# A two-layer attention and recurrence kernel on eight cores: divided bias sums, the drive's weight in two steps, values of four key tiles back to back

## The chip, the cores and the metric

The kernel is one program on the 8 cores of a Trainium2 chip. Cores 0 to 3 lie on one die, cores 4 to 7 on the other. Nothing is exchanged between cores. The metric is the device time of the slowest core in microseconds (us). TensorE is called PE in the rows, its weight loads PEld, VectorE DVE, ScalarE ACT, GpSimd POOL (in the text also Pool), and SyncE, which issues the DMAs here, SP.

## The reference, cut to what matters

Layer 0 is a cross-attention block with a feed-forward: `q = LN(x) @ Wq.T`, `kv = LN(ctx) @ Wkv.T`, 16 heads of 32 features, softmax, then

```
x = q_x + out @ Wo.T + bo
x = x + silu(x @ W1.T + b1) @ W2.T + b2
```

Layer 1 is a second cross-attention (8 heads of 64, the same context with another normalization) and then a recurrence with a state of 64:

```
x = residual + mha(LN(x), LN(ctx))
U = (LN(x) @ W_in.T + b_in) @ Bmat
s = silu(s @ A.T) + u_t            # over the 1024 tokens
x = x + states @ Cmat + mod        # mod from the mean of ctxb, @ W_prog.T
```

There are 2 batches of 1024 query tokens and 2048 context tokens, 512 features, a hidden width of 2048, all in float32.

## The kernel before, in words

**Tiling.** Each core takes 270 query tokens (TQ = 270, in 3 tiles of 90) of one batch and all 2048 context tokens of it (16 key tiles of 128, 4 blocks of 512). Features lie in 4 groups of 128 (KC = 4). A float32 product is made of float32r parts: each operand is split in a high part (rounded, mostly on ACT) and a low part (the rest, mostly on DVE), and three matmuls, high by high, low by high and high by low, are summed in PSUM.

**Stages.** `main` (L2563 and on) lists seven stages: the context (k and v of both layers and q of layer 0), the attention of layer 0 with its projection, the feed-forward, the queries of layer 1, the attention of layer 1 with its projection, the drive of the recurrence, and the steps with the output. Between two stages `meet` (L2577) is a barrier of all engines, and POOL clears semaphores. If the core's recurrence could not be cut in pieces a general path runs behind a check at the end; it does not run here.

**Context.** `groups` is an ordered list of (weight, block, feature group), each 12 matmuls on PE (L813). Tables keyed by a group say what else is done there: `beta_at` (the product of a weight's summed rows with ones, L759, that gives the bias which the normalization's shift makes), `high_at` and `low_at` (splitting of the next weight), `norm_at` (DVE normalizes a block's tokens, L633), `turn_at` (PE transposes them, L773). Before each `beta_at` product POOL scales the raw weight's four pieces (L207) and adds them up (L212), as listed in `gpsimd`, in the order root(1), K0, root(0), V0, K1, root(2), V1. Fillers (`keep_warm`, two records of L118 a call, products that nobody reads) stand at K0's third group (12 calls) and before K1's bias product (10 calls).

**Attention of layer 0.** `Attend` takes 4 heads a block: 4 blocks of 16 units, a unit being one key tile. PE makes scores of a unit (L1592), ACT the exponentials in two halves of 540 columns (L1460) into one of 4 buffers, PE the values (L1564). The column sums of the exponentials are kept by POOL for the first 540 columns (L1485) and by DVE for the other 540 in PSUM (L1531). A buffer comes free when PE, POOL and DVE are done with it. In the last block DVE also splits the projection's weight in 8 pieces (L1630, L1633), in the first 8 units. After the last unit come the split of w1's first piece (L1769, L1753), the reciprocals (L1508), the normalization (L1493) and the low part (L1512); the projection (L1659) runs with a filler of 7 calls before its last feature group.

**Feed-forward.** Before its first product (L1862) stand the split of w2's first piece on POOL (L1753), of the tokens on ACT and DVE (L1830), and 10 calls of filler on PE.

**Attention of layer 1.** First each head pair's maxima over all keys are taken for the shift of the exponent: small products (L1206), a fold on DVE (L1180, L1184) through a ring of 3, transposes (L1212), a row (L1216), and a DMA of that row into the queries (L1050). For the first pair of heads this stands ahead of the scores; for the others the steps are spread over the block before. Then for 4 blocks of 16 key tiles and 2 heads: scores (L1320), exponentials (L1139) into 4 buffers, column sums on POOL (L1169), and the values (L1275) of 2 key tiles at a time, 8 matmuls. Beside the first maxima `InputProduct` multiplies Bmat by W_in on PE (L2166, L2169); it loads W_in (1 MB), Bmat (128 KB) and A.T (16 KB) ahead of the keys, values and queries on SP's queue.

**Drive and steps.** `Drive`, a kind of `Normalize`, takes that product by [I | A.T] on PE (L2209), splits it (L1931, L1936), makes the mean (L2013), a filler of 10 calls, the product with the centred tokens (L2027), the variance (L2032), the bias (L2220, L2221), two fillers (7 and 12 calls) around the spread of the reciprocal deviation (L2006). Behind a barrier 24 serial steps follow, each one a product (L2338) and a silu (L2328), with filler between. `GiveOut` then adds and splits the states (L2461 to L2468), makes the output product (L2480, L2481), adds it up (L2472) and stores it, while a check of the pieces (L2302 to L2314) runs on DVE.

## Time and profile before

| | |
|---|---|
| device time, three runs | 658.64, 662.34, 661.54; median 661.54 us |
| the profiled execution's own time | 659.68 us |
| its span, core 3, the slowest | 657.9 us |
| spans of the 8 cores | 641.9 to 657.9 us |
| busy in the span | PE 614.2 (93%), DVE 366.9, POOL 258.4, ACT 245.9 us |
| DMA | 89.26 MB, mean 136 GB/s |

The span is the time from the first to the last instruction of one core; the time of a run is a little longer. A line of a timeline gives the start, the time in us, the engine, the line of the kernel, the operation, what it writes and reads, how many instructions were put together, and in brackets how long the engine was idle before and what released it. Matmuls overlap, so each shows a longer time than the distance to the next. The granted clock is a share of TensorE's full speed, 2.4 GHz; the lower level, 1.2 GHz, reads as 0.50.

### The profile page before, as it was taken

To read this page: it belongs to the slowest core of one execution; us is meant where nothing else is said; L and a number is where in the kernel's file an instruction comes from. 1 tells how busy PE (TensorE), PEld (TensorE's weight loads), DVE (VectorE), ACT (ScalarE), POOL (GpSimd) and SP (SyncE) were. 2 spreads that over 40 slices of the span, in tenths; PEclk is the share of its full clock that TensorE was granted. 3 is DMA by queue.
4 is the path that set the end of the run, shared out by engine and by line. 5 is a ranking of instruction groups with operands and counts; after the bars stand their busy time and mean duration, and the time that the engine had idled before them with its cause. 6 is when DMAs were issued, how large, how long until landed. Compare 5 with 4: busy or idle time off the path is not lost.

```text
span 657.9 us, 10319 instructions; the slowest of 8 cores (641.9 to 657.9 us)
## 1 busy us (share of the span) xinstructions
PE 614.2 (93%) x3749; PEld 454.0 (69%) x3749; DVE 366.9 (56%) x598; ACT 245.9 (37%) x511; POOL 258.4 (39%) x216
## 2 busy tenths in 40 slices
PE   7998999999999999999999979999879999999894
PEld 6887767677767767665555459998737666667773
DVE  4864854674567456525767763473744575724302
ACT  2531321112112211158788736651114445443210
POOL 1644310000002304139888852551326787751300
PEclk9887888888899999999999898998978999999955
DMA  8657325282623395459870306697299473000001
GB/s 227 193 164 177 130 64 177 80 229 65 208 65 144 120 253 171 158 132 253 212 223 3 129 1 211 214 229 186 95 230 205 107 190 129 1 2 9 1 1 37
DMA packets 50164, 89.26 MB, mean 136 GB/s; under 512 B 5135, under 2 KB 25743, under 8 KB 46429
## 3 DMA queue, kind: packets, MB, share of 16 engines
q1 hardware_dynamic: 50109, 88.55, 48.1%
q8 instruction: 31, 0.51, 0.3%
q14 instruction: 24, 0.20, 0.1%
HBM read 60.58 MB, written 27.93 MB: 135 GB/s over the span
## 4 chain that ended last, share of the span: by engine, by line
PE 70%; DVE 10%; DMA 5%; ACT 4%; issue 3%; POOL 3%; PEld 1%; POOLq 1%; SPq 1%; ACTq 0%; PEldq 0%; DVEq 0%
PE ctx_acc L813 26%; PE attend_scores L1592 7%; PE att_outs L1275 5%; PE att_scores L1320 5%; PE attend_outs L1564 5%; PE ctx_top_ps L551 3%; PE att_small L1206 3%; PE recur_given L118 2%; DMA ffn_raw<-w2T 2%; POOL ffn_w_lo L1753 2%; PE recur_z L2338 1%; DVE ctx_fold L578 1%; DMA ctx_w_raw<-wkv0T 1%; PE ctx_turned L773 1%; PE ffn_y L1875 1%
## 5 line engine op out<-in xcount | busy, mean ns | idle before, releaser
L578 DVE TENSOR_TENSOR ctx_fold<-ctx_fold,ctx_top_ps 128x1080 f32<-128x1080 f32 x60 | 76.5, 1275 | 32.1 <-PE ctx_top_ps L551 32.1
L1485 POOL TENSOR_TENSOR att_sums<-att_sums,att_probs 128x540 f32<-128x540 f32 x56 | 76.3, 1363 | 9.5 <-ACT att_probs L1460 2.2
L1460 ACT ACTIVATE att_probs<-attend_scores 128x540 f32<-128x540 f32 x128 | 72.7, 620 | 18.3 <-PE attend_scores L1592 16.6
L1169 POOL TENSOR_TENSOR att_sums<-att_sums,att_probs 128x540 f32<-128x540 f32 x48 | 64.4, 1343 | 20.1 <-ACT att_probs L1139 16.6
L1592 PEld LDWEIGHTS attend_scores<-att_q_stack,att_k_stack 97*128 97x128 f32 x256 | 37.2, 190 | 36.5 <-ACT att_probs L1460 34.2
L1139 ACT ACTIVATE att_probs<-att_scores 128x270 f32<-128x270 f32 x116 | 43.5, 399 | 45.2 <-PE att_scores L1320 44.1
L1531 DVE TENSOR_TENSOR attend_added<-attend_added,att_probs 128x540 f32<-128x540 f32 x60 | 43.6, 727 | 29.6 <-ACT att_probs L1460 29.0
L1592 PE MATMUL attend_scores<-att_q_stack,att_k_stack 97*128 97x270 f32 x256 | 56.3, 330 | 3.4 <-ACT att_probs L1460 3.1
L1184 DVE TENSOR_TENSOR att_fold<-att_fold,att_small 128x270 f32<-128x270 f32 x120 | 45.1, 430 | 25.5 <-PE att_small L1206 25.4
L813 PE MATMUL ctx_acc<-ctx_w_hi,ctx_x_hi 128*128 128x512 f32 x128 | 58.0, 453 | 1.1 <-DVE ctx_out_lo L665 1.1
L813 PE MATMUL ctx_acc<-ctx_x_hi,ctx_w_hi 128*128 128x512 f32 x128 | 57.5, 449 | 0.0
L813 PE MATMUL ctx_acc<-ctx_x_lo,ctx_w_hi 128*128 128x512 f32 x128 | 53.6, 418 | 0.0
L813 PE MATMUL ctx_acc<-ctx_x_hi,ctx_w_lo 128*128 128x512 f32 x128 | 53.5, 418 | 0.0
L813 PE MATMUL ctx_acc<-ctx_w_hi,ctx_x_lo 128*128 128x512 f32 x128 | 52.8, 412 | 0.0
L813 PE MATMUL ctx_acc<-ctx_w_lo,ctx_x_hi 128*128 128x512 f32 x128 | 52.7, 412 | 0.0
L512 POOL TENSOR_SCALAR ctx_var_eps<-ctx_mv 128x4 f32<-128x4 f32 (+1 forms) x5 | 1.1, 229 | 130.8 <-DVE ctx_mv L626 130.7
L731 ACT ACTIVATE ctx_out_rows<-ctx_acc 128x512 f32<-128x512 f32 x32 | 19.2, 599 | 83.3 <-PE ctx_acc L813 83.3
L1320 PE MATMUL att_scores<-att_q_stack,att_k_stack 128*128 128x270 f32 x232 | 47.0, 304 | 2.3 <-DMA att_q_stack<-att_top_row 2.3
L1564 PE MATMUL attend_outs<-att_probs,att_v 128*32 128x270 f32 x512 | 43.2, 410 | 0.4 <-ACT att_probs L1460 0.4
L1206 PE MATMUL att_small<-att_q_stack,att_k_stack 128*128 128x270 f32 x128 | 40.1, 355 | 2.9 <-DVE att_fold L1184 1.8
L1320 PEld LDWEIGHTS att_scores<-att_q_stack,att_k_stack 128*128 128x128 f32 x232 | 36.6, 198 | 5.9 <-issue 5.7
L1206 PEld LDWEIGHTS att_small<-att_q_stack,att_k_stack 128*128 128x128 f32 x128 | 24.8, 202 | 18.7 <-DVE att_fold L1184 10.0
(271 smaller groups left out, 1234.3 us busy)
## 6 DMA issues: line engine op xcount, KB each, us to landing
v<-ctx_out_rows SPq DMA_DIRECT2D x32, 256.0 KB, 2.5
k_lo<-ctx_out_lo SPq DMA_DIRECT2D x32, 256.0 KB, 2.2
att_v<-v SPq DMA_DIRECT2D x8, 1024.0 KB, 11.2
att_k_stack<-k_hi SPq DMA_DIRECT2D x16, 512.0 KB, 10.5
att_k_stack<-k_hi SPq DMA_DIRECT2D x22, 256.0 KB, 7.4
k_hi<-ctx_keys SPq DMA_DIRECT2D x16, 256.0 KB, 3.1
k_hi<-ctx_out_hi SPq DMA_DIRECT2D x16, 256.0 KB, 2.1
ffn_raw<-w1T SPq DMA_DIRECT2D x4, 1024.0 KB, 6.0
```

The costliest lines, as they stand in the source:

```text
L578: dve.tensor_tensor(fold, fold, full, ALU.max).then_inc(self.top_free, 1)
L813: ins = pe.matmul(self.acc[j % self.BANKS][:, 0:size], lhsT, rhs, start=(step == 0), stop=(step == 3 * KC - 1))
L1139: act.activation(self.probs[:, U % self.NBUF, h * TQ:(h + 1) * TQ], self.scores_bank(NH * U + h), ACT.Exp, scale=layer.scale).then_inc(sel ...
L1169: pool.tensor_tensor(acc, old, self.probs[:, (KT * n + u) % self.NBUF, :], ALU.add).then_inc(self.pooled, 1)
L1184: dve.tensor_tensor(fold, fold, bank[:, 0:TQ], ALU.max).then_inc(self.small_free, 1)
L1206: ins = pe.matmul(bank[:, 0:TQ], self.k_st[self.slot(g, h)][0][0:rows, kt * P:(kt + 1) * P], self.q_st[g][0][0:rows, h, :], start=True, st ...
L1320: ins = pe.matmul(self.scores_bank(X), k_st[s][0:rows, u * P:(u + 1) * P], q_st[s][0:rows, h, :], start=(s == 0), stop=(s == len(layer.sta ...
L1460: act.activation(out, self.scores[(self.HALVES * U + i) % 2], ACT.Exp, scale=self.layer.scale).then_inc(self.probs_ready, 1)
L1485: pool.tensor_tensor(acc, old, self.probs[:, U % self.NBUF, 0:half], ALU.add).then_inc(self.pooled, 1)
L1531: dve.tensor_tensor(self.added, self.added, new, ALU.add).then_inc(self.folded, 1)
L1564: ins = pe.matmul(self.outs[h * HD:(h + 1) * HD, 0:TQ], self.v_sb[:, n % 2, kt, h * HD:(h + 1) * HD], new[:, h * TQ:(h + 1) * TQ], start=( ...
L1592: ins = pe.matmul(self.scores[X % 2][:, h % PAIR, :], self.keys_of(NH * n + h)[0:self.ROW + 1, u * P:(u + 1) * P], self.q_st[n][0][0:self. ...
```

## The change

Part by part:

1. Context. K0's bias product is made before the last group of V0 instead of before the second of K0; V1's one group later, at V0's next block. K1's weight is split one group earlier. The query tokens are normalized one group earlier, and POOL waits for this normalization before V0's sum, and for the next block's before V1's sum. The 12 calls of filler at K0's third group go; at K1's bias product 10 calls become 4.
2. Attention of layer 0. POOL sums 432 of 1080 columns, DVE 648. The high and low parts of an output come a unit later. The pieces of the projection's weight are split in units 44 to 51 instead of 48 to 55. The w1 split comes behind the reciprocals and the low part on DVE.
3. The tokens of the feed-forward are split in the projection, each feature group as it is added; the feed-forward's 10 calls of filler go; each of its two weights has its own semaphore.
4. InputProduct. Instead of Bmat by W_in first, Bmat by [I | A.T] is made (4 products beside the first maxima, 128 KB and 16 KB loaded). W_in is loaded later, during the scores, into the room of a spent key slot, and 16 products of 128 by 128 by 128 (two records each) in the drive finish the weight, in two halves.
5. Drive. The mean comes first, the variance before the main product, tokens are split before the weight; fillers of (10, 12) calls become (0, 20).
6. Attention of layer 1. Values of 4 key tiles back to back (2 in the end of the last block), 6 buffers of exponentials instead of 4, one head's maxima 3 tiles ahead of the other's, the shift's row after the first head's scores.
7. Output. The states are added and split in three lots, steps 0 to 3, 3 to 6 and 6 to 8 of the last run, so that two lots lie beside the steps; the check's comparison stands before the last additions.

The diff, cut to its core:

```diff
-        self.beta_at = {at((K0, 1, 1)): K0, at((Q, 0, 1)): V0, at((K1, 1, 1)): K1, at((K0, 2, 1)): V1}
-
-        self.high_at = {at((V0, 1, 0)): K0, at((V0, 1, 2)): Q, at((Q, 0, 0)): K1, at((K1, 1, 1)): V1}
-        self.low_at = {at((V0, 1, 0)): K0, at((V0, 1, 3)): Q, at((Q, 0, 1)): K1, at((K1, 1, 2)): V1}
+        self.beta_at = {at((V0, 1, 3)): K0, at((Q, 0, 1)): V0, at((K1, 1, 1)): K1, at((V0, 2, 0)): V1}
+
+        self.high_at = {at((V0, 1, 0)): K0, at((V0, 1, 2)): Q, at((K0, 1, 3)): K1, at((K1, 1, 1)): V1}
+        self.low_at = {at((V0, 1, 0)): K0, at((V0, 1, 3)): Q, at((Q, 0, 0)): K1, at((K1, 1, 2)): V1}
...
-        self.norm_at = {at((K0, 1, 1)): 0}
+        self.norm_at = {at((K0, 1, 0)): 0}
...
+        pool.wait_ge(self.norm_done, self.tiles_before(0) + NQT)
         sum_beta(V0)
...
+        pool.wait_ge(self.norm_done, self.tiles_before(2) + RT)
         sum_beta(V1)
...
-                keep_warm(pe, K, self.top_ps[:, TB:2 * TB], 10)
+                keep_warm(pe, K, self.top_ps[:, TB:2 * TB], 4)
...
-                    if n == K0 and m == 2:
-                        keep_warm(pe, K, self.top_ps[:, TB:2 * TB], 12)
...
+        self.nbuf, self.lot = (4, 2) if self.nh > 2 else (6, 4)
...
+            first, second = ([("max", h, kt) for kt in range(KT)] for h in range(2))
+            self.steps = first[:self.AHEAD]
+            for kt in range(self.AHEAD, KT):
+                self.steps += [first[kt], second[kt - self.AHEAD]]
+            self.steps += [second[-self.AHEAD], ("turn", 0, 0)] + second[1 - self.AHEAD:] + [("turn", 1, 0), ("shift", 0, 0)]
...
+                if self.beside is not None and before is None:
+                    self.beside.load_last(sp, self.last_loaded)
...
-                    for x in steps[h:h + 1]:
+                    for x in steps[h:h + 1] if u != self.SHIFT_UNIT else steps[h - 1:h] if h else []:
...
-                    if h == layer.values_after[n == KC - 1] and U > layer.lag and (U - layer.lag) % 2:
-                        for V in (U - layer.lag - 1, U - layer.lag):
+                    lot = 2 if n == KC - 1 and u > layer.lag else layer.lot
+                    if h == layer.values_after[n == KC - 1] and U > layer.lag and (U - layer.lag) % lot == lot - 1:
+                        for V in range(U - layer.lag - lot + 1, U - layer.lag + 1):
...
+    POOL_COLS = 432
+    FOLD = (RT * TQ - POOL_COLS) // 2
...
-        pieces = [(stage, i) for stage in self.late for i in range(stage.PIECES)]
+        pieces = {KT * (KC - 1) - KC + i: i for i in range(2 * KC)}
...
-        self.following.split_first(dve)
         for step in range(CHUNKS):
             reciprocal(KC - 1, step)
         self.normalize(dve, KC - 1)
         keep_low(KC - 1)
+        self.following.split_first(dve)
...
+            if m and self.gives_tokens(before):
+                self.following.low_tokens(dve, m - 1)
...
-        keep_warm(pe, self.K, self.spare, 10)
...
-    def multiply(self, pe, piece):
-
-        if piece == 0:
-            pe.wait_ge(self.loaded, 48)
-        if piece < KC:
-            pe.matmul(self.wbt_ps[0:S, :], self.bmat[:, piece, :], self.w_in[:, piece, :], start=(piece == 0), stop=(piece == KC - 1))
-            return
-        for oc in range(KC):
-            ins = pe.matmul(self.bb_ps[0:S, 0:1], self.bmat[:, oc, :], self.K.col("b_in", oc), start=(oc == 0), stop=(oc == KC - 1))
-        ins.then_inc(self.multiplied, 1)
+    def load_last(self, sp, loaded):
+        sp.dma_start(self.w_in[:, :, :], self.A["w_in"].rearrange("(c p) i -> p c i", p=P)).then_inc(loaded, 16)
+
+    def multiply(self, pe, kc):
+
+        if kc == 0:
+            pe.wait_ge(self.loaded, 32)
+            pe.wait_ge(self.laid, 1)
+        ins = pe.matmul(self.both_ps[:, kc * P:(kc + 1) * P], self.bmat[:, kc * P:(kc + 1) * P], self.side, start=True, stop=True)
+        if kc == KC - 1:
+            ins.then_inc(self.multiplied, 1)
...
-    FILL = (10, 12)
+    FILL = (0, 20)
...
+    def make_weights(self, pe, before):
+        if before is None:
+            pe.wait_ge(self.in_loaded, 16)
+            for i in range(KC):
+                for kc in range(KC):
+                    ins = pe.matmul(self.prep[i // 2][:, i % 2, :], self.product.w_in[:, kc, i * P:(i + 1) * P],
+                                    self.product.both[:, kc, :], start=(kc == 0), stop=(kc == KC - 1))
+                if i % 2:
+                    ins.then_inc(self.w_loaded, 1)
...
+    LOTS = ((0, 3), (3, REST), (REST, SL))
...
+        for i, (a, b) in enumerate(self.LOTS):
+            if before is None:
+                dve.wait_ge(self.recurrence.h_done, (RUNS - 1) * SL + b)
+            ins = dve.tensor_tensor(by_step(self.states)[:, a:b], K.hist[0:S, a + 1:b + 1, 0:FULL],
+                                    K.drive[0:S, a + 1:b + 1, 0:FULL], ALU.add)
```

## Rows read from the trace of the kernel before

A row of a stretch reads: from:to, its length, then busy us (and records) of PE, PEld, DVE, ACT and POOL, the granted clock, the DMA share, GB/s.

**Rows 1.** The cores: time from first to last instruction, mean granted clock.

```profile
core 2: 655.3 us, clock 0.912
core 3: 657.9 us, clock 0.902
```

**Rows 2.** Core 3 by stretch: busy of five engines, clock, DMA share, GB/s.

```profile
286.00:382.00 96.00, 92.30 (x792) 48.15 (x792) 63.91 (x91) 75.84 (x138) 81.72 (x60) 0.98 0.59 157
470.30:494.00 23.70, 17.71 (x55) 8.99 (x55) 13.20 (x35) 2.16 (x4) 7.40 (x7) 0.75 0.88 223
494.00:592.60 98.60, 94.67 (x651) 67.92 (x653) 54.65 (x125) 49.22 (x136) 71.14 (x54) 0.97 0.44 106
620.60:646.00 25.40, 25.33 (x95) 18.04 (x96) 0.00 (x0) 5.40 (x25) 2.99 (x4) 0.53 0.00 1
```

**Rows 3.** Timeline, POOL, context: start us, us, engine, line, operation, count.

```profile
26.38 5.11 POOL L212 TENSOR_TENSOR ctx_w_raw<-ctx_w_raw 128x512 f32<-128x512 f32 x3
58.40 4.09 POOL L212 TENSOR_TENSOR ctx_w_raw<-ctx_w_raw 128x512 f32<-128x512 f32 x3
```

**Rows 4.** The timeline of DVE, context stage.

```profile
9.95 1.91 DVE L633 TENSOR_SCALAR ctx_x_in<-ctx_x_in,ctx_mv,ctx_rstd 128x512 f32<-128x512 f32 x4 [1.48 <-POOL ctx_rstd L514]
35.40 5.72 DVE L633 TENSOR_SCALAR ctx_x_q<-ctx_x_q,ctx_mv,ctx_rstd 90x512 f32<-90x512 f32 x3
78.63 4.42 DVE L633 TENSOR_SCALAR ctx_x_in<-ctx_x_in,ctx_mv,ctx_rstd 128x512 f32<-128x512 f32 x4
```

**Rows 5.** The timeline of PE, context stage.

```profile
26.24 0.43 PE L813 MATMUL ctx_acc<-ctx_w_hi,ctx_x_hi 128*128 128x512 f32 x1
38.33 3.38 PE L118 MATMUL ctx_top_ps<-kept_ident 128*128 128x128 f32 x24
62.54 4.16 PE L118 MATMUL ctx_top_ps<-kept_ident 128*128 128x128 f32 x20 [2.20 <-POOL ctx_w_raw L212]
83.76 0.55 PE L813 MATMUL ctx_acc<-ctx_w_hi,ctx_x_hi 128*128 128x512 f32 x1 [1.05 <-DVE ctx_out_lo L665]
```

**Rows 6.** The costliest groups on the page; attention of layer 0.

```profile
L1485 POOL TENSOR_TENSOR att_sums<-att_sums,att_probs 128x540 f32<-128x540 f32 x56 | 76.3, 1363 | 9.5 <-ACT att_probs L1460 2.2
L1531 DVE TENSOR_TENSOR attend_added<-attend_added,att_probs 128x540 f32<-128x540 f32 x60 | 43.6, 727 | 29.6 <-ACT att_probs L1460 29.0
```

**Rows 7.** The timeline of POOL in the first block of that attention.

```profile
291.19 20.62 POOL L1485 TENSOR_TENSOR att_sums<-att_sums,att_probs 128x540 f32<-128x540 f32 x14
```

**Rows 8.** POOL and PE between the first projection and the feed-forward.

```profile
389.85 4.97 POOL L1753 TENSOR_TENSOR ffn_w_lo<-ffn_raw,ffn_w_hi 128x512 fp32r<-128x512 f32 x4 [7.72 <-ACT ffn_w_hi L1783]
394.94 4.64 PE L118 MATMUL ffn_spare<-kept_ident 128*128 128x128 f32 x20 [3.40 <-POOLq L2577]
```

**Rows 9.** PE ahead of the scores of layer 1: core 3, then core 2.

```profile
482.13 1.97 PE L2166 MATMUL input_wbt_ps<-input_w_in,kept_x 128*64 128x512 f32 x2 [2.54 <-DMA kept_x<-aT]
494.09 2.14 PE L1320 MATMUL att_scores<-att_q_stack,att_k_stack 128*128 128x270 f32 x8 [2.30 <-DMA att_q_stack<-att_top_row]
...
501.00 2.14 PE L1320 MATMUL att_scores<-att_q_stack,att_k_stack 128*128 128x270 f32 x8 [2.26 <-DMA att_q_stack<-att_top_row]
```

**Rows 10.** The timeline of PE in the second block of layer 1.

```profile
521.30 1.13 PE L1275 MATMUL att_outs<-att_probs,att_v 128*64 128x270 f32 x8
522.36 0.39 PE L1206 MATMUL att_small<-att_q_stack,att_k_stack 128*128 128x270 f32 x1
```

**Rows 11.** The timeline of PE in the drive.

```profile
602.86 1.16 PE L2209 MATMUL drive_prep_ps<-kept_x 64*128 64x128 f32 x8 [0.72 <-DVEq L2577]
606.47 2.50 PE L118 MATMUL drive_rstd_ps<-kept_ident 128*128 128x128 f32 x20 [0.43 <-DVE drive_w_lo L1936]
616.27 2.88 PE L118 MATMUL drive_mean_ps<-kept_ident 128*128 128x128 f32 x24
```

**Rows 12.** Core 2 over its 24 steps, by stretch, columns as in rows 2.

```profile
627.30:643.00 15.70, 15.66 (x95) 11.45 (x95) 0.00 (x0) 5.27 (x24) 2.99 (x4) 1.00 0.00 1
```

**Rows 13.** The timeline of DVE after the steps.

```profile
646.16 0.62 DVE L2461 TENSOR_TENSOR give_states<-kept_hist,kept_drive 64x264 f32<-64x264 f32 x1 [25.66 <-ACT kept_hist L2328]
```

More of the change, by code:

```diff
@@ L1962, in vector @@
         K, x = self.K, self.source(before)
-        if not self.ahead(before):
-            for kc in range(KC):
-                self.split_low(dve, kc)
         dve.wait_ge(self.mean_done, 1)
@@ L1973, in vector @@
                               ALU.subtract).then_inc(self.x_split, 1)
+        if not self.ahead(before):
+            for kc in range(KC):
+                self.split_low(dve, kc)
         ident = K.ident[0:MQ, 0:MQ].unsqueeze(1).broadcast_to([MQ, NQT, MQ])
```

252 lines of the change are left out of this document (155 added, 97 removed).

## The prediction

> **What bounds the kernel now.** I read the cores first: 2 and 3 are the late ones, with the lowest mean clock, so what counts is what reaches both [rows 1]. Then core 3 by stretch [rows 2]: TensorE (PE) is busy in 92.3 of 96.0 us of layer 0's attention and 94.7 of 98.6 us of layer 1's scores. It bounds both, but idles 3.7 and 3.9 us. The stretch in between, 470.3 to 494.0, is another kind: PE busy 17.7 of 23.7 us, clock 0.75, DMA share 0.88. The 24 serial steps take 25.4 us at clock 0.53 on core 3, but 15.7 us at clock 1.00 on core 2 [rows 2, 12]. Last, the timelines around each edit.
>
> The sum is made on core 3 of the profiled execution: span 657.9, its own time 659.68, so 1.8 outside the span; it lies 1.9 us under the median of the three runs, 661.54.
>
> **1. Context: the bias sums. −3.3 us.** The product for K0's bias moves two groups ahead, to before the group that starts at 26.24 [rows 5]. Its weights are summed on Pool; the three last adds of that sum begin at 26.38 and take 5.11 us beside VectorE (DVE), while the same three take 4.09 at 58.40 [rows 3]. Since DVE's next weight split is now queued behind this bias, Pool has the second price or a little less and ends near 30.1: PE stands 3.9 us where it did not before. What goes is the 24 filler matmuls at 38.33, 3.38 us including the wait for the three query tiles that they cover [rows 5]. Those tiles take 5.72 us on DVE beside Pool's sum, against 1.91 for four alone [rows 4]; with the sum divided they are ready before PE asks. Net +0.6.
> K1: the 20 filler records at 62.54 take 4.16 us, 0.208 each, after a wait of 2.20 for Pool [rows 5]. Keep_warm goes from 10 calls to 4, so 12 records fewer: −2.5. Its split is moved one group ahead, but ScalarE does it before it empties a bank, and Pool starts behind DVE's low part, so I count nothing there; it could take up to the 2.2 us of that wait.
> V1: four tiles take 4.42 us beside Pool's sum [rows 4] and PE then waits 1.05 us at 83.76 for what DVE does next [rows 5], and about 0.4 a little later. Pool's sum now waits for these tiles: −1.4. It then ends some 3 us later, and the product that needs it is moved on by as much or more, to V1's next block.
> Bounds: −7 (the wait at K1 also goes) to +2 (K0's stall whole and no gain at V1).
>
> *A rule to weigh.* VectorE's normalization took 1.91 us for four tiles alone and 5.72 for three beside Pool [rows 4]. The Trainium skill, "SBUF — State Buffer", section "SBUF: two separate sides", says that VectorE and GpSimd share a port pair, held by one of them for a whole instruction. By that rule a full Pool add is paid at each of the three tiles, and the division returns all of it; by the rows alone it might be a share only. The sum is the same, since PE sees the end of the waiting and no more.
>
> **2. Attention of layer 0. −4.0.** Pool adds 540 columns in 1363 ns [rows 6], one each 1.47 us (20.62 / 14) with no idle between [rows 7], while PE needs about 1.39 a unit (15 units of the first block, 22.2 us by the same timeline, hold 0.1 for starting). So Pool falls behind, the four probability buffers run full and PE waits for ScalarE that waits for Pool. With 432 columns Pool takes about 1.07; DVE, at 727 ns for 540, goes to about 0.84 for 648 [rows 6] and stays under 1.39, except where the out0 weight's pieces stand beside it (0.4 to 0.9 each), now in units 44 to 51. PE's idle in the stretch is 3.7 us and the clock's 0.98 is another 1.9 [rows 2], 5.6 in all; start and end keep 1.6 of it. Bounds: −5.6 to 0 (DVE's chain with pieces, reciprocals and longer adds takes Pool's place). If DVE's cover is gone, a late unit costs what it costs now in the last block.
>
> **3. Into the feed-forward. −1.7.** Pool's low part of w2 starts at 389.85 and takes 4.97 [rows 8], so the barrier stays where it is or comes 0.4 us later; tokens are split on ScalarE and DVE beside the projection and hidden by it. The 20 fillers, 4.64 us at 0.23 each, go [rows 8]; but they also covered the token split (about 2.2 us of them) and brought the clock up, so the first products now run at the lower level. I take it that they lose what the fillers took beyond their price at full clock, 20 × (0.23 − 0.12) = 2.2 [rows 8, 11], and 0.7 more for the later barrier: 4.64 − 2.9 = 1.7. Bounds −3.5 to +1.
>
> **4. Ahead of layer 1's scores. −4.8.** PE waits at its 25th small product for aT, which lands behind the 1 MB of w_in, till 482.13; then come w_in's products [rows 9]. Without w_in's 1 MB and its four wide products the maxima's chain would end near 484.6. But the row that shifts the queries goes by DMA behind the rest of the loads. The stretch moves 223 GB/s at share 0.88 [rows 2]: 1.05 MB less end 4.7 us earlier. So scores start near 489.3 instead of 494.09. Core 2 stands 25.8 us in this stretch and starts scores at 501.00 [rows 9], and may gain 6.8. Bounds −7.5 to −3. The new order of the maxima is itself worth nothing where DMA ends last.
>
> **5. Scores of layer 1. −3.0.** Eight value matmuls of two tiles start 0.13 us apart, 1.06 in all, and the next small product then takes 0.39 instead of 0.29 [rows 10]; at entry about the same again. With four tiles back to back 13 of the turns go, 0.23 us each. Behind the 16 matmuls (2.1 us) ScalarE and DVE run dry and then have eight small folds to do at 0.43 against PE's 0.39, which the three rings take up. Bounds −6 to +1.
>
> **6. Drive. +1.8.** The 8 products of 1.16 us and the wait behind them go, and the 20 fillers of 2.50 [rows 11]; the 32 records of the new second step, 128 wide as the fillers are at 0.12 us (2.88 / 24) [rows 11], cost 3.8: even. The second filler grows from 12 to 20 calls, 16 records at 0.12: +1.9, on the path, as the barrier stands behind it. Bounds 0 to +4 (w_in's 1 MB, loaded late, is hidden by 100 us of scores with a DMA share of 0.44 [rows 2]).
>
> **7. GiveOut. −0.8.** Of the four DVE steps that begin with 0.62 us for 264 columns [rows 13], 1.4 us in all, only the last quarter is left behind the steps. Bounds −1.2 to 0.
>
> Sum −3.3 −4.0 −1.7 −4.8 −3.0 +1.8 −0.8 = −15.8; 659.68 − 15.8 = 643.9 for the profile and, 1.9 above it, **645.8** for the median.
>
> **The rivals.**
> *A, steps at full clock on every late core.* Core 3 would save 25.4 − 15.7 = 9.7 us more [rows 2, 12]; core 2, already there, becomes the last: 655.3 + 1.8 − 15.8 + 1.9, less 2 for its front, 641. The longer filler speaks for it; a wait of 1.5 us between it and the first step, in which the clock of core 3 fell before, speaks against.
> *B, core 2 loses it.* Same terms, its steps cold: 641 + 9.7 = 651.
> *C, gains do not add.* What is gained in 4 and 5 is taken back since DMA ends last and DVE's folds bind the lots of four: −15.8 + 7.8 gives 653.6.
> *D, slower: the clock falls for want of fillers.* The place is the context behind K0's new stall of 3.9 us with no filler in it, and the start of the feed-forward. Fillers at the lower level took 0.208, those at the higher 0.120 [rows 5, 11]: a stretch in which the clock is down costs 0.73 of its length at full clock. To undo 15.8 and add 3.3 takes 26 us of such work on the latest core, so it decides only if the clock stays down for half a block of attention or eight groups of the context. Against it: today's stall at 62.54 cost a few us of low clock, not more. Time: 665.
> The wait for aT ended with PE at clock 0.75 over the stretch [rows 2]. The Trainium skill, "TensorE: Matmul & The Clock Gate", section "HAM oscillation — how this bites in real kernels", says that PE waits between bursts bring the lower clock back and that each following burst then starts cold. By this rule both removals in 1 and 3 are paid back in part, and the earlier aT in 4 earns more; that is rival D and the lower end of term 4.
> *E, the reorder does less than it says.* The divided sums leave DVE's chain as it was (terms 1 and 2 at zero): 645.8 + 7.3 = 653.
>
> **Chances.** Forecast 0.45 (own range 641 to 650), A 0.15, B 0.13, C 0.10, E 0.10, D 0.07. The range leaves out D and the far ends of A: 634 to 656. Half a per cent is 3.3 us, which this kernel's times just tell from nothing: faster is under 658.2, 0.89; same 0.06; slower 0.05.
>
> **What would show it.** 1: Pool's K0 adds end near 30, PE idles nearly 4 us before a group of V0 and no filler stands at 38; L633 takes under 2 us each time. 2: unit pace 1.39 in every block, no PE waits for ScalarE at the tenth unit. 3: no L118 ahead of the first feed-forward product. 4: the small products run through without a wait for aT, and the wait before the first score is longer than 2.3 us and ends by DMA. 5: value matmuls x16, 25.0 us a block instead of 26.0. 6: 40 filler records before the steps. 7: one short set of DVE steps after the last silu. The forecast falls if a stretch of clock 0.5 stands in the attention, if the lots of four make PE wait for ScalarE or DVE, or if core 2's steps take 25 us.

## The result, and the profile after

The changed kernel takes 651.62 us (median of 4 executions, 649.5 to 653.38) against 660.5 for the kernel before, timed beside it; the ratio of the times is 0.9861, interval 0.9817 to 0.9905. Forecast were 645.8 us and a range of 634 to 656: faster it is, by 8.9 us and not by 15.8. Some executions are disturbed on the cores of a die, with a lower granted clock and a longer time: the ratios and intervals of this document leave them out, the medians take all executions.

The cores come first again. The view is that of [rows 1], for the changed kernel: time from first to last instruction and mean granted clock.

```profile
core 0: 634.6 us, clock 0.941
...
core 3: 646.4 us, clock 0.927
...
core 5: 651.5 us, clock 0.917
```

The latest core is another one, on the other die. Stretch by stretch, from the records of every core in one profiled execution of each kernel (us). A stretch runs from the first PE record of a stage to that of the next; the second projection starts at the end of the last value product, the end at that of the last step's product:

| stretch | core 3 before | core 3 after | core 5 before | core 5 after | median of 8 before | after | term of the sum |
|---|---|---|---|---|---|---|---|
| context | 286.0 | 270.5 | 273.4 | 270.9 | 274.8 | 270.2 | −3.3 |
| attention, layer 0 | 97.3 | 93.2 | 98.5 | 109.1 | 98.6 | 93.2 | −4.0 |
| first projection | 15.9 | 13.8 | 13.9 | 13.8 | 14.6 | 13.8 | −1.7 with the next |
| feed-forward | 51.7 | 59.1 | 62.1 | 54.2 | 52.2 | 55.1 | |
| queries of layer 1 | 19.4 | 18.1 | 18.1 | 18.1 | 19.6 | 18.9 | 0 |
| ahead of the scores | 23.8 | 20.6 | 25.0 | 20.6 | 23.6 | 20.5 | −4.8 |
| scores, layer 1 | 100.9 | 105.5 | 100.1 | 107.9 | 101.0 | 107.9 | −3.0 |
| second projection | 7.8 | 7.9 | 7.8 | 7.9 | 7.8 | 7.9 | 0 |
| drive | 17.8 | 19.1 | 17.8 | 19.2 | 17.8 | 19.1 | +1.8 |
| 24 steps | 25.3 | 24.7 | 15.7 | 15.7 | 25.0 | 15.7 | 0 |
| end | 12.0 | 13.8 | 12.1 | 14.2 | 12.0 | 14.1 | −0.8 |

Without the steps, the medians fall by about 1 us in all: what the context, the attention and the stretch ahead of the scores brought, the scores, the feed-forward, the drive and the end took back. Core 3 gained more: in the profiled execution of before, cores 2 and 3 ran some 150 us of their context at a granted clock of 0.81, and it took 286.0 and 288.2 us there, 273.4 to 275.7 on the other six. That made these two the latest, and the sum of the prediction stands on one of them. No core of the changed kernel's profiled execution shows it; runs 1 and 3 show it again, on two cores each, so it is not the change that took it away. The steps took 15.7 us on five cores of eight instead of two; that is a matter of its own, below.

**Context.** Timelines of POOL, PE and DVE on core 3, which answer to [rows 3 to 5] (start us, us, engine, line, operation, count):

```profile
26.33 4.09 POOL L213 TENSOR_TENSOR ctx_w_raw<-ctx_w_raw 128x512 f32<-128x512 f32 x3
...
30.47 1.87 PE L767 MATMUL ctx_top_ps<-kept_ones,ctx_w_raw 128*128 128x1 f32 x8 [3.29 <-POOL ctx_w_raw L213]
...
33.63 0.63 PE L819 MATMUL ctx_acc<-ctx_w_hi,ctx_x_hi 128*128 128x512 f32 x1
...
64.36 1.05 PE L118 MATMUL ctx_top_ps<-kept_ident 128*128 128x128 f32 x8
...
34.99 1.45 DVE L638 TENSOR_SCALAR ctx_x_q<-ctx_x_q,ctx_mv,ctx_rstd 90x512 f32<-90x512 f32 x3
```

K0's new stall is there, 3.29 us for 3.9 worked out; three tiles take 1.45 us instead of 5.72; and at K1 the fillers start without a wait and at full clock, 0.13 us a record instead of 0.208. Behind the new stall the clock reads 0.50 for 3.4 or 6.8 us on every core, as it did on none before: the products there take 0.63 us, those ahead of the stall 0.39.

**Attention of layer 0.** The page's groups, as in [rows 6]:

```profile
L1509 POOL TENSOR_TENSOR att_sums<-att_sums,att_probs 128x432 f32<-128x432 f32 x56 | 64.2, 1146 | 27.8 <-ACT att_probs L1484 26.3
...
L1555 DVE TENSOR_TENSOR attend_added<-attend_added,att_probs 128x648 f32<-128x648 f32 x60 | 50.3, 838 | 36.2 <-ACT att_probs L1484 35.6
```

Core 3 over the whole stretch, with the columns of [rows 2]:

```profile
270.50:363.70 93.20, 91.11 (x800) 48.23 (x800) 69.37 (x91) 75.72 (x138) 68.79 (x60) 1.00 0.63 162
```

POOL now idles 27.8 us, nearly all for ScalarE, and PE is busy in 91.1 of 93.2 us. The longer DVE add costs 838 ns as worked out (0.84). The first block of 16 units takes 22.3 us in both kernels, 1.39 a unit: POOL's lag of 0.08 us a unit reaches PE only in the later blocks (the last took 28.2 us on core 3, now 25.5).

**Into the feed-forward.** The timeline of DVE and of PE on core 0, where [rows 8] stood:

```profile
367.02 2.50 DVE L1812 CAST ffn_w_hi<-ffn_raw 128x512 fp32r<-128x512 f32 x4
369.45 2.48 DVE L1796 TENSOR_TENSOR ffn_w_lo<-ffn_raw,ffn_w_hi 128x512 fp32r<-128x512 f32 x4
371.86 0.89 DVE L1673 SCALAR_TENSOR_TENSOR kept_x<-out_acc,kept_cols,kept_x 128x270 f32<-128x270 f32 x2
...
375.48 0.59 PE L1911 MATMUL ffn_z<-ffn_x_hi,ffn_w_hi 128*128 128x270 f32 x1 [6.04 <-DVEq L2682]
```

The split of w1, which now stands behind the low part, keeps the projection's additions waiting until 371.86, and PE idles 6.04 us. The barrier comes 13.8 us after the projection's first product on every core, where the fillers behind it began after 11.1 to 11.6 before. I had looked for POOL at this barrier.

**Scores of layer 1.** The timeline of PE on core 3 where the second block begins, as in [rows 10], then of SP there:

```profile
499.31 0.29 PE L1226 MATMUL att_small<-att_q_stack,att_k_stack 128*128 128x270 f32 x1
501.52 0.79 PE L1340 MATMUL att_scores<-att_q_stack,att_k_stack 128*128 128x270 f32 x2 [1.93 <-issue]
...
503.59 3.87 PE L1295 MATMUL att_outs<-att_probs,att_v 128*64 128x270 f32 x16
...
498.99 0.72 SPq L1067 DMA_DIRECT2D att_q_stack<-att_top_row  x1
```

The row that shifts the queries is issued at 498.99 and the block's first scores begin at 501.52, after 1.93 us in which PE idled. Then 16 value products take 3.87 us, half speed; the clock reads 0.5 from 501.0 to 507.8. The kernel before issued this DMA at 544.23 in the block after, and had 8 value products between it and the scores at 545.71 (timeline of PE, core 3, kernel before):

```profile
544.65 1.13 PE L1275 MATMUL att_outs<-att_probs,att_v 128*64 128x270 f32 x8
545.71 0.52 PE L1320 MATMUL att_scores<-att_q_stack,att_k_stack 128*128 128x270 f32 x2
```

**The end.** The timeline of DVE on core 3, against [rows 13]:

```profile
632.90 0.33 DVE L2551 TENSOR_TENSOR give_states<-kept_hist,kept_drive 64x99 f32<-64x99 f32 x1 [25.08 <-ACT kept_hist L2410]
...
635.66 0.27 DVE L2563 TENSOR_TENSOR give_s_both<-give_states,give_s_both 64x66 fp32r<-64x66 f32 x1
```

The first lot starts after the last silu, not after the 19th: three lots one after another, 3.0 us, where one took 1.4. The code says why: the old wait for all 24 steps still stands ahead of the loop (not shown in the cut diff, where it is an unchanged line).

### The profile page after: what moved, and what is told of

It reads as the page before. It is cut to its first block, busy times and chain, and to the rows that moved or that the text cites. A ratio compares the mean times of both kernels' runs of the same rounds, so it can differ in the third digit from the quotient of the medians.

```text
span 651.5 us, 10260 instructions; the slowest of 8 cores (634.6 to 651.5 us)
## 1 busy us (share of the span) xinstructions
PE 599.1 (92%) x3711; PEld 441.9 (68%) x3711; DVE 363.3 (56%) x606; ACT 246.3 (38%) x511; POOL 246.1 (38%) x216
## 4 chain that ended last, share of the span: by engine, by line
PE 65%; DVE 12%; DMA 5%; issue 4%; ACT 4%; POOL 3%; PEld 2%; SPq 1%; PEldq 1%; DVEq 0%; POOLq 0%; ACTq 0%
PE ctx_acc L819 20%; PE attend_scores L1616 9%; PE attend_outs L1588 7%; PE att_outs L1295 5%; PE att_scores L1340 4%; PE att_small L1226 4%; PE ctx_top_ps L556 3%; PE ffn_y L1924 2%; DVE ctx_fold L583 2%; PE ffn_z L1911 2%; DVE ctx_w_lo L602 2%; DMA ctx_w_raw<-wkv0T 1%; PE recur_given L118 1%; DMA ffn_raw<-w2T 1%; POOL ctx_w_raw L213 1%
## 5 line engine op out<-in xcount | busy, mean ns | idle before, releaser
L1509 POOL TENSOR_TENSOR att_sums<-att_sums,att_probs 128x432 f32<-128x432 f32 x56 | 64.2, 1146 | 27.8 <-ACT att_probs L1484 26.3
L1189 POOL TENSOR_TENSOR att_sums<-att_sums,att_probs 128x540 f32<-128x540 f32 x48 | 67.2, 1400 | 17.7 <-ACT att_probs L1159 13.1
L1555 DVE TENSOR_TENSOR attend_added<-attend_added,att_probs 128x648 f32<-128x648 f32 x60 | 50.3, 838 | 36.2 <-ACT att_probs L1484 35.6
L1616 PEld LDWEIGHTS attend_scores<-att_q_stack,att_k_stack 97*128 97x128 f32 x256 | 43.8, 225 | 38.8 <-ACT att_probs L1484 35.6
L1616 PE MATMUL attend_scores<-att_q_stack,att_k_stack 97*128 97x270 f32 x256 | 62.7, 369 | 0.9 <-ACT att_probs L1484 0.5
L819 PE MATMUL ctx_acc<-ctx_x_hi,ctx_w_hi 128*128 128x512 f32 x128 | 54.1, 422 | 0.0
L819 PE MATMUL ctx_acc<-ctx_w_hi,ctx_x_lo 128*128 128x512 f32 x128 | 51.7, 404 | 0.0
L819 PE MATMUL ctx_acc<-ctx_w_lo,ctx_x_hi 128*128 128x512 f32 x128 | 51.7, 404 | 0.0
L736 ACT ACTIVATE ctx_out_rows<-ctx_acc 128x512 f32<-128x512 f32 x32 | 19.2, 599 | 85.2 <-PE ctx_acc L819 85.2
L1588 PE MATMUL attend_outs<-att_probs,att_v 128*32 128x270 f32 x512 | 50.8, 475 | 0.3 <-ACT att_probs L1484 0.3
L819 PE MATMUL ctx_acc<-ctx_x_lo,ctx_w_hi 128*128 128x512 f32 x128 | 50.4, 394 | 0.0
L819 PE MATMUL ctx_acc<-ctx_x_hi,ctx_w_lo 128*128 128x512 f32 x128 | 50.4, 394 | 0.0
L1295 PE MATMUL att_outs<-att_probs,att_v 128*64 128x270 f32 x256 | 37.1, 432 | 0.0
```

Source lines behind the costliest of these rows:

```text
L819: ins = pe.matmul(self.acc[j % self.BANKS][:, 0:size], lhsT, rhs, start=(step == 0), stop=(step == 3 * KC - 1))
L1189: pool.tensor_tensor(acc, old, self.probs[:, (KT * n + u) % self.NBUF, :], ALU.add).then_inc(self.pooled, 1)
L1295: ins = pe.matmul(self.outs[h * HD:(h + 1) * HD, 0:TQ], self.v_sb[:, n % 2, kt, h * HD:(h + 1) * HD], new[:, h * TQ:(h + 1) * TQ], start=( ...
L1509: pool.tensor_tensor(acc, old, self.probs[:, U % self.NBUF, 0:part], ALU.add).then_inc(self.pooled, 1)
L1555: dve.tensor_tensor(self.added, self.added, new, ALU.add).then_inc(self.folded, 1)
L1588: ins = pe.matmul(self.outs[h * HD:(h + 1) * HD, 0:TQ], self.v_sb[:, n % 2, kt, h * HD:(h + 1) * HD], new[:, h * TQ:(h + 1) * TQ], start=( ...
```

## The experiments

Stretch times below are medians of the 8 cores in one profiled execution of each kernel, and the readings rest on them. Runs 1 to 4 and 6 to 9 have one to three executions each, too few to compare device times: their shortest were 653.89, 651.96, 661.49, 663.78, 652.23, 643.07, 650.8 and 642.86 us. The kernel before, timed beside the runs, took 651 to 662 us in most of its executions.

**1. Lots of two.**

```diff
-        self.nbuf, self.lot = (4, 2) if self.nh > 2 else (6, 4)
+        self.nbuf, self.lot = (4, 2) if self.nh > 2 else (6, 2)
...
-    FILL = (0, 20)
+    FILL = (0, 12)
```

> The changed kernel with values of two key tiles at a time in layer 1 (six buffers and the new order of the maxima stay) and the drive's last filler at 12 calls instead of 20. Stretches are medians of the cores. Scores of layer 1 (first score to last value product; before 101.0 us, changed 107.9). Theory L, the lots of four themselves cost, since ScalarE and DVE run dry behind 16 value products: 101 or less. Theory S, the row that shifts the queries lands late because no lot lies between it and the next block: also about 101 here, since with lots of two one lies at unit 15 again, but then the third run below also comes down. Drive: 19.1 us falls by 16 records of 0.12, to 17.2. Steps: if the longer filler is what kept the clock up (5 of 8 cores took 15.7 us, against 2 of 8 before), at most 3 of 8 do now; if it is chance, any number.

Scores 102.0 instead of 107.9, and no low clock in any block on any core. Drive 17.7, where 17.2 was expected. Steps 15.7 on 7 of 8 cores.

**2. Old order, one wait for the steps, w1 early.**

```diff
-        if NH == 2:
+        if False:
...
-                    for x in steps[h:h + 1] if u != self.SHIFT_UNIT else steps[h - 1:h] if h else []:
+                    for x in steps[h:h + 1]:
...
+        self.following.split_first(dve)
         for step in range(CHUNKS):
...
-        self.following.split_first(dve)
...
-        if before is None:
-            dve.wait_ge(self.recurrence.h_done, RUNS * SL)
```

> The changed kernel with three edits in three stretches. (a) The maxima and the shift row in the order of the kernel before, lots of four kept: theory S says scores stay near 105 to 108 us, as still no lot covers the row; theory O, that the new order costs, says 101. The stretch ahead of the scores (20.5 us) stays if DMA ends last there, and grows by about 1 if the order mattered. (b) The wait for all 24 steps, which stands ahead of the loop over the three lots of the output, is taken away (each lot has its own): the end stretch falls from 14.1 to 11.3 us; a rival, that small DVE instructions are slow as such, says 14. (c) DVE splits w1's first piece ahead of the reciprocals as before: the stretch from the first projection product to the feed-forward's first falls from 13.8 to about 11.5 if DVE's chain sets that barrier; if POOL's split of w2 does, it stays.

(a) 102.4, between the two theories, and of two kinds: 99.9 to 102.5 on five cores, 105.8 to 106.6 on the three whose clock fell at all three block borders (on four of the five it fell at the last alone, on one at none). (b) The end takes 11.6, and 11.3 and 11.2 in runs 3 and 8, which lack the wait too: the wait was the whole of the loss. (c) 13.4, and 11.5 on one core only. DVE's chain sets the barrier in either order: in this trace and in that of the changed kernel, on every core, its last low part of the tokens ends 0.10 us before the feed-forward's first product. Where the split of w1 stands earlier, its low part runs beside POOL's and takes 4.7 us on seven cores; on the core with 11.5 it takes 2.49.

**3. The row under a lot; the feed-forward's fillers back.**

```diff
-        self.SHIFT_UNIT = KT - 2
+        self.SHIFT_UNIT = KT - (3 if NH == 2 else 2)
...
+                    if u == self.SHIFT_UNIT and h == 0:
+                        for x in steps[:1]:
+                            self.product(pe, n + 1, x, self.small)
...
+        keep_warm(pe, self.K, self.spare, 10)   # feed-forward
...
-        if before is None:
-            dve.wait_ge(self.recurrence.h_done, RUNS * SL)
```

> The changed kernel with the shift row made at unit 13, after head 0's scores and ahead of the lot of 16 value products there, instead of at unit 14. Theory S: the DMA lands under the lot, no wait at the next block, no fall of the clock in its train: scores 97 to 99 us. Theory L: 105 or more. Also the feed-forward's 10 calls of filler are back: theory D, that the second weights' DMA gates the stage from the barrier on, says projection and feed-forward together stay at 69 us (13.8 + 55.1 now), with the first products at full clock; theory F, that the lost clock costs, says they fall by 1 to 3. The wait for all steps is taken away as in the second run: end stretch 11.3 us.

Scores 102.7, where theory S said 97 to 99: the falls of the clock are gone but for two, one on each of two cores, not the whole loss. From the starts of the exponentials, a middle block takes 26.9 us here, 26.4 in a block of the changed kernel that kept its clock, 26.0 before: packing the 34 steps into 13 units costs 0.5 more than the wait that it hides. Fillers: projection 17.8 with the feed-forward at 54.6, 72.4 in all instead of 68.9. Taking them out was right, by some 3.5 us; both theories missed, as neither expected a loss. On seven cores the clock did not fall in the feed-forward, and it took 52.1 to 56.3 us there: the low clock at its start is little of its length.

**4. Context undone, POOL at 540 columns.**

```diff
-        self.beta_at = {at((V0, 1, 3)): K0, at((Q, 0, 1)): V0, at((K1, 1, 1)): K1, at((V0, 2, 0)): V1}
+        self.beta_at = {at((K0, 1, 1)): K0, at((Q, 0, 1)): V0, at((K1, 1, 1)): K1, at((K0, 2, 1)): V1}
...
-        pool.wait_ge(self.norm_done, self.tiles_before(0) + NQT)
...
-    POOL_COLS = 432
+    POOL_COLS = 540
```

> The changed kernel with the context's tables, POOL's two waits and its fillers as before, and POOL adding 540 columns again in layer 0's attention. Context goes from 270.2 back to 274.8 us if these edits are its whole gain; if the gain was that no core fell to 0.81 of the clock in that run, it stays at 270. Attention of layer 0: 93.2 back to 97 to 98.6 if POOL's 1.47 us a unit was the bound; if moving the weight's pieces did it, 94 to 95.

Context 277.0, attention 96.6. Both edits are worth about what the table shows: 4.6 to 6.8, and 3.4 of the attention's 5.4. The attention's loss stands in the last block alone: 29.1 us on core 1, 25.5 on core 3 of the changed kernel, with the three blocks ahead of it alike.

**5. Four things undone.** Lots of two, the old order, no wait for all steps, 12 calls: the edits of 1 and of 2 (a), (b).

> The changed kernel with lots of two key tiles, the old order of the maxima and of the row, the one wait for all steps taken away, and 12 calls of last filler in the drive. Scores of layer 1: 101.0 to 101.4 us (the new order cost 0.33 a block and the lots of four more than they gave); end stretch 11.5; drive 17.7. Steps: 15.7 us on most cores, if the place of the clock's fall against the 1.2 us gap decides and 12 calls put it well (7 of 8 cores in the first run with 12, 5, 2, 1 and 2 of 8 with 20); 2 or 3 of 8, if that was chance. Sum against the changed kernel: 6.8 + 2.6 + 1.4, 10.8, and up to 9 more on cores whose steps stay at full clock: 651.6 goes to 641, or 636 if the slowest core profits. Theory C, that a gain on every core is eaten by falls of the clock elsewhere, says 647 or more.

642.14 us, for 641 expected; ratio 0.9741 (0.9675 to 0.9807). Scores 101.2, end 11.8, drive 17.7, each about as expected. The steps took 24.9 to 25.6 on all 8 cores: 12 calls are not what keeps the clock.

**6. The query weights later.** Run 5 with 20 calls again, and this edit:

```diff
             if q == 4 and before is None:
                 self.beside.load(sp)
+            if q == 6 and before is None:
                 self.queries.load(sp)
```

> As the run before but with 20 calls of filler, and the 1 MB of layer 1's query weights loaded two pieces later in the feed-forward. Theory B, DMA binds the feed-forward on the cores that take 58 to 60 us there, as ScalarE waits 9 to 11 us for w2's pieces: the slow cores come down to 54 to 56, the others stay. If the clock's fall at the start is what costs, nothing changes. Steps with 20 calls: about 2 of 8 cores at full clock, if the number of calls matters.

No core's feed-forward exceeds 56.6 us, median 54.0. Over the profiled kernels without the ten filler calls it took more than 57.9 us on 19 of 56 cores with the load in its old place and on none of 32 with this one (57.8 at most). What ScalarE waited for on core 1 around the feed-forward, changed kernel, then this run (view of waits: us, times, longest):

```profile
ACT ffn_w_hi L1845 <- DMA ffn_raw<-w2T: 10.6, 2, 5.4
...
ACT ffn_w_hi L1845 <- DMA ffn_raw<-w1T: 5.5, 2, 3.2
```

```profile
ACT ffn_w_hi L1846 <- DMA ffn_raw<-w2T: 5.1, 2, 3.0
...
ACT ffn_w_hi L1846 <- DMA ffn_raw<-w1T: 2.0, 2, 1.2
```

And 7 of 8 cores ran their steps at full clock with 20 calls, after 5, 2, 1 and 2 of 8 with the same 20 in the changed kernel and in runs 2, 3 and 4: the number of calls does not decide it.

**7. Filler in the first units of layer 0's attention.** Run 5 and this edit:

```diff
+                if U < 2:
+                    keep_warm(pe, K, self.sum_ps, 3)
```

> As the first of these with 3 calls of filler in each of the first two units of layer 0's attention, where PE waits 0.5 us for ScalarE. If that wait starts the falls that made the first block of that attention run at half clock (5 of 32 cores so far, 16 us each), no core has one; with 5 of 32 a single run shows this weakly. Attention of layer 0: 93.2 stays or grows by up to 1. Steps: again mostly 15.7 if 12 calls do it.

No fall there, though this trace does not test it (see the steps, below), attention 93.9, so the filler costs 0.7. Steps 24.7 to 25.4 on all 8.

**8. Filler in the wait for the row.** The changed kernel without the wait for all steps, and this edit:

```diff
+                            if n:
+                                keep_warm(pe, K, self.scores_bank(X), 6)
                             pe.wait_ge(self.shift_loaded, 16 * (n + 1))
```

> The changed kernel with 6 calls of filler (12 records, 1.5 us at full clock) in front of PE's wait for the shift row at the blocks after the first, and the one wait for all steps taken away. Theory S2, that the wait itself costs 1 to 1.3 us a block and the rest of the loss is the clock, which falls since PE idles in it: scores fall from 107.9 to 102 to 103 with no low stretch in the blocks. If the clock falls for another reason (the run of 16 value products), it stays at 105 to 108. End stretch 11.4.

Scores 101.9, with the lots of four and the new order in place. The timeline of PE at the same spot of core 3:

```profile
499.36 1.60 PE L118 MATMUL att_scores<-kept_ident 128*128 128x128 f32 x12
500.84 0.52 PE L1342 MATMUL att_scores<-att_q_stack,att_k_stack 128*128 128x270 f32 x2
...
502.04 2.04 PE L1295 MATMUL att_outs<-att_probs,att_v 128*64 128x270 f32 x16
```

The row is issued at 498.90, so the scores begin 1.9 us after its issue, filler or not. Nothing is faster but the clock: the 16 value products take 2.04 us instead of 3.87, and no block of any core has a low stretch. The idle wait was what brought the clock down, and the clock was 6 of the 6.9 us.

**9. Filler before the steps.** Run 6 with 12 calls in the drive, and this edit:

```diff
+        keep_warm(pe, self.K, self.spare, 5)
         pe.wait_ge(self.step_loaded, 16)
```

> As the run with the query weights later (its four undone edits too), with 12 calls of last filler in the drive and 5 calls behind the barrier, in front of PE's wait for the probes, where PE idled 1.2 to 1.5 us on every core before its first step. In the 80 core records so far the steps ran at full clock or at half by where that wait fell between the moments at which the clock changes. If the wait itself is the cause, all 8 cores take about 15.7 us now, although 12 calls gave 0 of 8 in two of three runs. If the low activity of the steps is the cause, some cores still take 24 to 25. Feed-forward: no core over 57 us, as in that run, if the query weights' MB was what slowed it. Drive 17.7.

Steps 15.7 us on all 8 cores. The timeline of PE on core 3, the changed kernel and then this one:

```profile
602.10 4.66 PE L118 MATMUL drive_mean_ps<-kept_ident 128*128 128x128 f32 x40
607.97 0.30 PE L2420 MATMUL recur_z<-kept_hist,recur_step 128*64 128x62 f32 x2 [1.21 <-DVE kept_hist L2376]
```

```profile
607.57 1.38 PE L118 MATMUL recur_given<-kept_ident 128*128 128x128 f32 x10 [0.37 <-ACTq L2682]
608.88 0.33 PE L2422 MATMUL recur_z<-kept_hist,recur_step 128*64 128x62 f32 x2
```

In the 80 core records before this run PE idled 1.2 to 1.5 us here, and 27 kept the clock. With the wait filled it is 24 of 24, in this and the next two runs. In one trace most cores reach the place at nearly the same distance from the moments at which the clock is seen to change, and whole kernels came out at 0 or 7 of 8: a count of 8 cores is nearly one sample, and the 24 are three. The five short executions of run 11 bear them out: none of their 40 cores has a mean clock under 0.953, where the traced cores of run 5, all with slow steps, have at most 0.937.

**10. Filler before the feed-forward too.** Run 9 and this edit:

```diff
+        if before is None and self.filler:
+            keep_warm(pe, self.K, self.spare, 18)   # behind the first projection
```

> As the run before, with 18 calls of filler more behind the first projection's last product, where PE idles 6.0 us until the feed-forward's first. They end before that barrier, so the projection stretch stays at 13.8 to 14.0; the feed-forward's first products run at full clock instead of half for 6.8 us, so its stretch falls by 2.5 to 3.4 us, if PE bounds it there, or stays, if the weights' DMA does. Device time: 642.1 of the run with four undone less 9.4 for the steps, 2 for the query weights and 0 to 3 here: 628 to 631, and about 640 if one core's first attention block falls to half clock, as 7 of 80 cores' did.

The projection stays at 13.8, PE's idle time ahead of the feed-forward falls from 6.0 to 2.0 us, the first product runs at full clock (0.39 us, 0.59 in the changed kernel), and the stretch takes 52.3 to 56.9, median 55.1, not shorter than 54.2 in run 9. But the fall was put off and not taken away: on all eight cores the clock reads 0.50 for 3.4 us from the first products on, where it had for 3.0 to 4.0 in the changed kernel. So this run does not set the clock against the DMA; runs 3 and 6 do. The times are 628.43 and 628.89, and four of 638.19 to 641.64, median 638.7 against 660.18 for the kernel before beside it. The ratio of 0.9609 (0.9523 to 0.9695) rests on the two short ones alone.

**11. Filler before the attention.** Run 10 with two calls in front of the first scores, and the edit of 7.

> As the run with filler before steps and feed-forward, with 2 calls of filler in front of the first scores of layer 0's attention and 3 in each of its first two units, where PE idles 0.3 and 0.5 us. Cores whose first attention block fell to half clock took 14 to 16 us longer there: 12 of the 96 core records so far, and the device times of the run before lie at 628 to 629 twice and at 638 to 642 four times, which fits one such core in those. Theory G, those waits start the falls: no core's attention over 95 us, and device times of 627 to 631 in most executions. Theory P, the short first units' low activity does it whatever the waits: times spread over 628 to 642 again. The filler's own cost: 0.7 us on each core.

Five executions lie at 629.96 to 631.99, one at 647.9; median 630.67, against 638.7 for the run before and 661.47 for the kernel before beside it (ratio 0.9611, 0.955 to 0.9672). Two of 48 core spans exceed 632 us, both in the one long execution, where in run 10 it was 6 of 48, in four executions. Theory G fits and is not shown: two late cores remain, in an execution without a trace, and the traced one does not test it (see the steps, below). On seven cores the clock did not fall in the feed-forward, and it took 52.4 to 56.1 us there. Against the kernel before, this one stands at 0.961 and the changed kernel at 0.986.

## Why the prediction was right or wrong

The direction and the range held; of the size, 8.9 us came of 15.8, and by another way than the one worked out. The seven terms, forecast at −15.8, come to about −0.5 in the medians. From the latest core before (core 3) to the latest after (core 5) the span fell by 6.3 us: the steps gave 9.6 of it, which the forecast put at nothing, and all the rest together took 3.3 of it back. That the time lay in the range is in part luck. By the prediction's steps:

1. *Context, −3.3: −4.6.* K0's stall as worked out, 0.6 us shorter. Under-sized at K1, where I "counted nothing" for the wait of 2.20 us: it went as a whole, and the fillers ran at full clock for it. The Trainium skill, "SBUF — State Buffer", section "SBUF: two separate sides", has VectorE and GpSimd take turns on a shared port pair, an instruction at a time. The trace agrees with it: normalization takes 1.45 us for three tiles once POOL waits, 5.72 beside POOL's sum. Rival D's first place, the clock behind K0's stall, came true on every core, at its small size.
2. *Attention, −4.0: −5.4.* The mechanism was right, the term short, since part of the old stretch ran at half clock on seven of eight cores. Run 4, with 540 columns again, loses 3.4. The prediction's 22.2 us are the time of 16 units and not of 15.
3. *Feed-forward, −1.7: +2.1 with the projection. A step that failed.* Removing the fillers did gain (run 3), so the sign of that edit was right. What failed is "the barrier stays where it is or comes 0.4 us later": it came 2.2 to 2.7 later, as DVE now splits w1 and the tokens ahead of it, and that chain ends last (run 2). I had also taken PE for the bound of the stage. On the cores that take long there ScalarE waits for the weights' DMA, and the query weights' MB stands in its way (run 6). The loads of the third and fourth weight pieces are issued at the barrier, and the old fillers gave them 2.3 to 4.3 us; but run 3 gave this time back, and the feed-forward fell by 0.5 alone. Why it is still 2.4 longer than before there is open.
4. *Ahead of the scores, −4.8: −3.0. A step that failed.* It is the row's DMA "behind the rest of the loads". The scores began 2.0 us after its issue (473.41 to 475.40), as before (492.15 to 494.09, 1.9). The chain of maxima ended last instead: the row was issued 18.7 us into the stretch, not near 14.3 as the 484.6 of the prediction would have it, since the small products ran at half clock, 0.40 us each. Nor did the earlier aT earn clock, as the prediction expected of it: it read 0.50 for 23.9 us in and behind this stretch, for 10.2 and 6.8 before. The timelines of PE and SP, core 3, changed kernel:

```profile
456.29 9.10 PE L1226 MATMUL att_small<-att_q_stack,att_k_stack 128*128 128x270 f32 x23 [0.15 <-DVE att_fold L1204]
...
475.40 1.01 PE L1340 MATMUL att_scores<-att_q_stack,att_k_stack 128*128 128x270 f32 x3 [2.35 <-DMA att_q_stack<-att_top_row]
...
473.41 0.78 SPq L1067 DMA_DIRECT2D att_q_stack<-att_top_row  x1
```

5. *Scores, −3.0: +6.9. The step that failed most.* I priced what the lots of four remove and never asked what had covered the row's DMA. The lot of two at unit 15 had; with lots of four none lies between unit 14 and the next block. What the lots give back, the wait takes: a middle block at full clock takes 26.4 us with lots of four and the wait (run 8) and 26.4 with lots of two (run 1), where 25.0 was forecast. The new order costs 0.4 a block (26.0 in run 5), and the clock, which falls in the wait, costs 6.0 (107.9 against 101.9, run 8).
6. *Drive, +1.8: +1.4.* The exchange of products came out even as worked out (17.7 with 12 calls, 17.8 before); the calls cost 1.5 and not 1.9.
7. *Output, −0.8: +2.1. A step that failed.* The diff holds the old wait as an unchanged line above the loop. I read the lots' waits and not that line. Without it the end takes 11.2 to 11.6 us (runs 2, 3 and 8), 0.3 to 0.7 less than before: the lots are worth about what I gave them.

Of the rivals, B has the nearest time, 651, and not its reason: core 2 kept its clock. C was right that the gain in the scores is taken back, by the wait and the clock and not by DVE's folds. E falls by run 4.

**The steps.** The forecast had them at half clock on the latest core, rival A at full clock on all late ones. It was five of eight. The prediction lets the clock of core 3 fall in the wait of 1.5 us ahead of the steps; the trace of before has it fall at 622.2, 1.6 us after the first step began. Core 5, which had the steps fast, was last all the same, for rival D's reason in a place that the prediction names only as a sign against it: its first attention block ran at half clock. Core 5, the timeline of PE and then the stretch, columns as in [rows 2]:

```profile
270.94 0.74 PE L1616 MATMUL attend_scores<-att_q_stack,att_k_stack 97*128 97x270 f32 x4 [0.34 <-PEq L2682]
272.20 1.03 PE L1616 MATMUL attend_scores<-att_q_stack,att_k_stack 97*128 97x270 f32 x4 [0.52 <-ACT att_probs L1484]
```

```profile
273.90:314.90 41.00, 41.00 (x224) 20.89 (x224) 16.82 (x20) 20.81 (x37) 19.81 (x18) 0.50 0.75 178
```

That is 224 records in 41 us, and 15.9 us more than on the other cores. A fall of 37 to 41 us at the start of this block is in 11 of the 72 core records with the new context and no filler there, in none of 16 with the filler (runs 7 and 11), and in none of 16 with the old context, of which one fell for 20.5 us in the block after. The traces say more on when it comes. The clock changes at evenly spaced moments of a trace. On 16 of the 72 cores such a moment came 2.8 to 3.1 us after the block's first score, and 14 of these fell there (the 11 and three shorter falls); of the other 56 none did. On no core of runs 7 and 11 did a moment come then, so these two runs do not test the filler; with the old context it came so on one core, which did not fall, so nothing is shown on the context either. The kind of loss that D describes was real, and D asked for 26 us of work at the low clock where core 5 did about 25; its time of 665 did not come, and its cause, the removed fillers, is not seen here: the waits of 0.34 and 0.52 us ahead of this fall stand in the kernel before too. What in the block's start brings it is not shown. The rule of the Trainium skill, "TensorE: Matmul & The Clock Gate", section "HAM oscillation — how this bites in real kernels", pointed the right way: waits between bursts bring the clock down. The trace agrees in the scores and before the steps, where filling waits of 1.2 to 1.9 us kept the clock up (runs 8 and 9).

## What to carry to other kernels

When work is put together in larger lots, list what lay under the lots that go: here a DMA of 2 KB lost its cover. When waits are divided by pieces, look for the old wait in the unchanged lines. And put filler into waits of PE such as these (1.2 to 1.9 us) that end in a fixed place: filler inside the wait cost 0.2 us at most here and was worth 6 us in the scores and 9 us in the steps, while filler that moves the next stage's start (the feed-forward's ten calls) cost 3.5.

## What the runs showed of the hardware

A wait of PE of 1.2 to 1.9 us can be followed by a low clock, or not: the same instructions in eight cores of one execution came out both ways. Before the steps it was in 53 of 80 core records, and in none of 24 once the wait was filled. In layer 1's scores the low stretches lasted 3.4 or 6.8 us. In the attention of layer 0 they lasted 37 to 41 us on 11 of 72 cores (6.8 to 13.7 on three more), with PE busy all the time (41.00 of 41.00 us on core 5) and with no longer wait near their start than 0.34 and 0.52 us.

A third level of the granted clock, 0.81, stood for some 150 us in the context on two cores of one die in three of the thirteen traces (before, runs 1 and 3), and made that stretch 12 to 18 us longer.
